# Turning the weights between the first scores, with ScalarE's plain copies in SBUF and GpSimd's residues

### What does this kernel compute?

```python
theta, phi, g = xf @ W_theta + b_theta, xf @ W_phi + b_phi, xf @ W_g + b_g   # 32 columns each
attn = jax.nn.softmax(jnp.einsum('bnf,bmf->bnm', theta, phi), axis=-1)       # 1024 x 1024 a batch
x = x + jnp.einsum('bnm,bmf->bnf', attn, g) @ W_out + b_out
...
qkv = _ln_t(t) @ W_qkv.T                      # second layer: W_qkv is 768 x 256
...
gh = relu(einsum('bsd,hd->bsh', x, gfc1_w) + gfc1_b)      # third layer: gfc1_w is 256 x 256
g = (einsum('bsh,eh->bse', gh, gfc2_w) + gfc2_b).mean(axis=1)
lng = ln_g + LN_MERGE * (tv_ln_g - ln_g).sum(axis=0)
```

### Which lines change?

In the first step `set_up(0)` to `set_up(7)` are issued ahead of the scores 4 to 11, each in the place of three filler transposes; the other scores have the filler in bank 3. ScalarE does all its roundings before the first exponential, and copies each piece that has a residue a second time, unrounded, into `w_kept`, which is the memory of `qk`, not used yet. GpSimd subtracts the rounded part from that copy, behind its addition of `b_out`. ScalarE also makes the two small copies that VectorE made. A bank is free again after ScalarE's copy (`wt_kept`). VectorE has only its seven additions left between the exponentials.

```diff
--- before.py
+++ after.py
@@ -162,6 +162,7 @@
         kv_proj = sb("kv_proj", [P, CC, C])
         numer_slots = [numer[:, 0, :], numer[:, 1, :], q_t[:, 0, :], q_t[:, 1, :]]
         numer_sum = x_t[:, 0, :]
+        w_kept = qk[:].rearrange("p t n -> p (t n)")
         xn2 = q_t[:].rearrange("p c n -> p (c n)").rearrange("p (t n) -> p t n", n=C)
         gate_hidden = val[:].rearrange("p t n -> p (t n)").rearrange("p (c n) -> p c n", n=N)
         part_a.close()
@@ -209,8 +210,8 @@
                                        for name in ("kept_hi", "kept_lo", "xc_loaded")]
         tv_loaded = [sem(f"tv_loaded{i}") for i in range(RING)]
 
-        masks_made, consts_made, wt_ready, wt_hi, wt_lo, w_out_loaded = map(
-            sem, ["masks_made", "consts_made", "wt_ready", "wt_hi", "wt_lo", "w_out_loaded"])
+        masks_made, consts_made, wt_ready, wt_hi, wt_lo, wt_kept, w_out_loaded = map(
+            sem, ["masks_made", "consts_made", "wt_ready", "wt_hi", "wt_lo", "wt_kept", "w_out_loaded"])
 
         (xt_ready, xt_act, xt_dve, proj_ready, stack_hi, stack_copied, stack_lo, bias_rows_loaded, w2_turned, b1_turned, gt_ready, g_ready, scores_ready, max_done,
          max_split, max_t_ready, max_rows, st_ready, exp_done, summed, av_ready, ao_ready, x_biased, wout_ready, x1_done) = map(sem, [
@@ -427,6 +428,14 @@
                                         ALU.add).then_inc(x_biased, 1)
 
             bias_x(0)
+
+            for i, (parts, kept) in enumerate([
+                    ((w_qkv_lo[:, c, first * P:first * P + w], w_qkv_hi[:, c, first * P:first * P + w]),
+                     w_kept[:, c * 3 * C + first * P:c * 3 * C + first * P + w])
+                    for c in range(CC) for first, w in ((0, 512), (4, 256))] + [
+                    ((gfc1_lo[:].rearrange("p c n -> p (c n)"), gfc1_hi[:].rearrange("p c n -> p (c n)")), w_kept[:, 6 * C:8 * C])]):
+                pool.wait_ge(wt_kept, i + 1)
+                nc.gpsimd.tensor_tensor(parts[0], kept, parts[1].bitcast(F32), ALU.subtract).then_inc(wt_lo, 1)
             def turned(dst, src):
 
                 return nc.gpsimd.tensor_copy(dst.rearrange("p (n q r) -> p n q r", q=8, r=16),
@@ -484,6 +493,18 @@
                 else:
                     dst, src = (w_proj_t, gfc1_hi)[i - 4][:].rearrange("p c n -> p (c n)"), ps[:, bank, :]
                 nc.scalar.activation(dst, src, ACT.Copy).then_inc(wt_hi, 1)
+                if i < 4:
+                    kept = w_kept[:, c * 3 * C + first * P:c * 3 * C + first * P + w]
+                    nc.scalar.activation(kept, src, ACT.Copy).then_inc(wt_kept, 1)
+                elif i == 5:
+                    nc.scalar.activation(w_kept[:, 6 * C:8 * C], src, ACT.Copy).then_inc(wt_kept, 1)
+
+            def small_weights():
+
+                act.wait_ge(wt_ready, 7)
+                nc.scalar.activation(gfc2_t[:].rearrange("p c n -> p (c n)"), ps[:, 6, 0:CC * EXPERTS], ACT.Copy).then_inc(wt_kept, 1)
+                act.wait_ge(wt_ready, 8)
+                nc.scalar.activation(ln_merged[:].rearrange("p a n -> p (a n)"), ps[:, 7, :], ACT.Copy).then_inc(wt_kept, 1)
 
             act.wait_ge(consts_made, 1)
 
@@ -561,8 +582,9 @@
                 if two:
                     transposed_qk(b, 1, 0)
                 if not two:
-                    for i in range(4):
+                    for i in range(6):
                         round_weights(i)
+                    small_weights()
                 if one:
                     for u in range(2 * TILES):
                         act.wait_ge(st_ready, n * 2 * TILES + u + 1)
@@ -570,8 +592,6 @@
                             act.wait_ge(summed, n * SUMS + max(1, u // 2 - 4))
                         nc.scalar.activation(numer_slots[u // 2 % 4][:, (u % 2) * HALF:(u % 2 + 1) * HALF], ps[:, u % 3, :],
                                              ACT.Exp).then_inc(exp_done, 1)
-                        if not two and u % 2 and u // 2 in (4, 5):
-                            round_weights(u // 2)
                         if two and u in (3, 11):
                             transposed_dots(b, u // 11)
                     act.wait_ge(av_ready, n + 1)
@@ -821,25 +841,6 @@
                     nc.vector.tensor_tensor(numer_sum, numer_slots[m % 4], numer_slots[0] if m == 1 else numer_sum,
                                             ALU.add).then_inc(summed, 1)
 
-            def residues_weights(pieces):
-
-                for i in pieces:
-                    bank = 4 + i % 4
-                    if i < 4:
-                        c, first, w = i // 2, 4 * (i % 2), (512, 256)[i % 2]
-                        parts, w0 = [x[:, c, first * P:first * P + w] for x in (w_qkv_lo, w_qkv_hi)], ps[:, bank, 0:w]
-                    else:
-                        parts, w0 = [x[:].rearrange("p c n -> p (c n)") for x in (gfc1_lo, gfc1_hi)], ps[:, bank, :]
-                    dve.wait_ge(wt_hi, i + 1)
-                    nc.vector.tensor_tensor(parts[0], w0, parts[1].bitcast(F32), ALU.subtract).then_inc(wt_lo, 1)
-
-            def small_weights():
-
-                dve.wait_ge(wt_ready, 7)
-                nc.vector.tensor_copy(gfc2_t[:].rearrange("p c n -> p (c n)"), ps[:, 6, 0:CC * EXPERTS]).then_inc(wt_lo, 1)
-                dve.wait_ge(wt_ready, 8)
-                nc.vector.tensor_copy(ln_merged[:].rearrange("p a n -> p (a n)"), ps[:, 7, :]).then_inc(wt_lo, 1)
-
             def dve_batches(b, n, f):
                 one, two = n is not None, b is not None
                 taken[dve_step1] = taken[dve_step2] = 0
@@ -856,12 +857,7 @@
                 if one:
                     dve_part1_rows(n)
                 if not two:
-                    residues_weights(range(4))
-                    sum_numerators(n, range(1, 6))
-                    residues_weights([5])
-                    sum_numerators(n, [6])
-                    small_weights()
-                    sum_numerators(n, [7])
+                    sum_numerators(n, range(1, TILES))
                 if two:
                     for g in range(1, CHUNKS):
                         transposed_qk(b, g)
@@ -1163,7 +1159,7 @@
                     pe.wait_ge(w_loaded, 16 * 4)
                     pe.wait_ge(masks_made, MASKS)
                 if i >= 4:
-                    pe.wait_ge(wt_lo, i - 3)
+                    pe.wait_ge(wt_kept, i - 3)
                 if i < 4:
                     c, first, blocks = i // 2, 4 * (i % 2), (4, 2)[i % 2]
                     for k in range(blocks):
@@ -1394,13 +1390,17 @@
                     if one and 1 <= t <= SCORE_TILES:
                         for u in range(2 * TILES * (t - 1) // SCORE_TILES, 2 * TILES * t // SCORE_TILES):
                             if not two:
-                                keep_busy(3 if u else 20, 7)
+                                if u == 0:
+                                    keep_busy(20, 7)
+                                elif 4 <= u < 12:
+                                    set_up(u - 4)
+                                else:
+                                    if u == 1:
+                                        pe.wait_ge(g_ready, 1)
+                                    keep_busy(3, 3)
                             scores(n, u)
                     if two and HT <= t < TILES - 1:
                         transpose_qk(b, 0, t - HT)
-                if not two:
-                    for i in range(4):
-                        set_up(i)
                 if one:
                     pe.wait_ge(max_split, n + 1)
                     tr(ps[0:STACK, 3, C:C + P], neg_max_split[:], ident[:]).then_inc(max_t_ready, 1)
@@ -1433,9 +1433,10 @@
                                       4: weighted_columns, 5: lambda: head_dots(b, 1)})
                     head_dots_by_token(b, 1)
                 elif one:
-                    softmax_block(n, {m: lambda m=m: set_up(m) for m in range(4, TILES)})
+                    softmax_block(n, {})
                     pe.wait_ge(wt_hi, 6)
-                    pe.wait_ge(wt_lo, 7)
+                    pe.wait_ge(wt_kept, 7)
+                    pe.wait_ge(wt_lo, 5)
                     pe.wait_ge(w_out_loaded, 16 * 4)
                 else:
                     pe.wait_ge(x1_done, B * TILES)
```

### What does the profiler show before the change?

How to read it: one execution, slowest core, us unless ns; L and a number is a source line. 1 busy time by engine, 2 the same in 40 slices (tenths; PEclk the granted TensorE clock), 3 DMA queues, 4 the chain that set the end, 5 groups by cost and what they waited for, 6 DMA issues and landing times.

```text
span 604.2 us, 10069 instructions
## 1 busy us (share of the span) xinstructions
PE 571.7 (95%) x3608; PEld 446.1 (74%) x3608; DVE 424.8 (70%) x1072; ACT 283.5 (47%) x519; POOL 116.7 (19%) x106
## 2 busy tenths in 40 slices
PE   5999999999999999899999989999999999999994
PEld 4847874968738688477786864447999999999993
DVE  3786766898668986789513753598569779779747
ACT  3165565355653565632654234434444444444441
POOL 3300500006000060000501000005541541541500
PEclk9998999999999999999999999998999999999998
DMA  5602200151000120000882138940202023023001
GB/s 182 235 1 84 75 1 2 50 212 35 0 0 0 63 94 0 1 1 33 219 238 100 44 139 303 415 187 2 71 2 104 21 85 104 24 81 104 30 6 69
DMA packets 18458, 51.60 MB, mean 85 GB/s; under 512 B 2765, under 2 KB 5488, under 8 KB 15353
## 3 DMA queue, kind: packets, MB, share of 16 engines
q1 hardware_dynamic: 17320, 50.94, 24.3%
q10 hardware_dynamic: 1104, 0.23, 0.2%
HBM read 37.53 MB, written 12.58 MB: 83 GB/s over the span
## 4 chain that ended last, share of the span: by engine, by line
PE 78%; DVE 12%; ACT 5%; issue 3%; DMA 1%; DVEq 0%; ACTq 0%; SPq 0%; POOL 0%
PE ps L1238 30%; PE ps L1585 15%; PE ps L1543 5%; PE ps L1495 5%; PE ps L1345 2%; PE ps L1553 2%; PE ps L1266 2%; PE ps L1470 2%; PE ps L1279 2%; PE ps L1288 2%; DVE q_t L765 2%; DVE neg_halves L783 2%; PE ps L1307 2%; DVE x_t L821 1%; DVE xn_lo L709 1%
## 5 line engine op out<-in xcount | busy, mean ns | idle before, releaser
L637 ACT ACTIVATE h_hi<-ps,b_now 128x512 fp32r<-128x512 f32 x64 | 44.1, 688 | 81.9 <-PE ps L1238 81.9
L1132 DVE TENSOR_TENSOR h_lo<-h_f,h_hi 128x512 fp32r<-128x512 f32 x64 | 47.4, 740 | 44.9 <-ACT h_f L640 44.9
L1585 PE MATMUL ps<-w_hi,h_hi 128*128 128x256 f32 x256 | 72.3, 282 | 0.6 <-issue 0.6
L1585 PE MATMUL ps<-w_hi,h_lo 128*128 128x256 f32 x256 | 72.4, 283 | 0.0
L1585 PE MATMUL ps<-w_lo,h_hi 128*128 128x256 f32 x256 | 72.4, 283 | 0.0
L460 POOL TENSOR_TENSOR xb<-xc,b_now 128x256 f32<-128x256 f32 x32 | 37.1, 1190 | 141.7 <-DVE xc L991 141.7
L783 DVE TENSOR_REDUCE neg_halves<-ps 128x1 f32<-128x512 f32 x64 | 40.0, 684 | 21.3 <-PE ps L1266 21.1
L1238 PE MATMUL ps<-xc_hi,w_hi 128*128 128x512 f32 x128 | 51.5, 403 | 0.4 <-DVE idle L980 0.4
L1585 PEld LDWEIGHTS ps<-w_hi,h_hi 128*128 128x128 f32 x256 | 48.9, 191 | 3.8 <-issue 1.0
L1238 PE MATMUL ps<-xc_lo,w_hi 128*128 128x512 f32 x128 | 51.1, 399 | 0.0
L1585 PEld LDWEIGHTS ps<-w_lo,h_hi 128*128 128x128 f32 x256 | 48.9, 191 | 2.4
(11 more groups left out here) (225 smaller groups left out, 1299.2 us busy)
## 6 DMA issues: line engine op xcount, KB each, us to landing
tv_slots<-in_L_ffn_tv_W_dram SPq DMA_DIRECT2D x13, 1024.0 KB, 7.9
xin<-in_x_dram SPq DMA_DIRECT2D x4, 1024.0 KB, 4.9
t<-in_x_dram SPq DMA_DIRECT2D x4, 1024.0 KB, 6.0
normal_t<-xn_hi SPq DMA_DIRECT2D x8, 512.0 KB, 4.0
normal_t<-xn_lo SPq DMA_DIRECT2D x8, 512.0 KB, 4.3
xc_hi<-normal_t SPq DMA_DIRECT2D x8, 512.0 KB, 4.9
xc_lo<-normal_t SPq DMA_DIRECT2D x8, 512.0 KB, 5.6
out_dram<-res SPq DMA_DIRECT2D x7, 512.0 KB, 3.5
```

The lines of the kernel that those rows point to most:

```text
L637: nc.scalar.activation(h_hi[:, j, :], ps[:, j % 2, :], ACT.Relu, bias=b1_now[:, half, j:j + 1])
L1132: nc.vector.tensor_tensor(h_lo[:, j, :], h_f32[:, j % 2, :], h_hi[:, j, :].bitcast(F32), ALU.subtract).then_inc(h_split, 1)
L1585: last = mm(ps[:, 4 + 2 * half + i // 2, (i % 2) * C:(i % 2 + 1) * C], hs[:, j, tok], ws[:, j, :], start=(j == 0 and k == 0 and i % 2 == 0 ...
```

### How fast was the old version?

| | before |
|---|---|
| median of 3 runs | 606.29 us |
| profiled execution, its own time | 606.0 us |
| its span in the trace | 604.2 us |
| TensorE busy | 571.7 us (95%) |
| VectorE busy | 424.8 us (70%) |
| ScalarE busy | 283.5 us (47%) |
| GpSimd busy | 116.7 us (19%) |
| mean granted TensorE clock | 0.991 |

### What did the forecast say?

VectorE was taken to set the first step's pace: 0.90 us won between its additions less 0.2 us for the pieces between scores gives 0.7 us, hence 605.6 us, range 604.3 to 607.3 us, with TensorE's clock the uncertain term.

### What happened to the run time?

The edit hardly moved the run time (+0.44%).

The changed kernel takes 607.97 us (median of 18 executions, 606.44 to 611.68), the kernel before 605.82 us in the same comparisons (18 executions, 604.93 to 606.37). The ratio is 1.0044, with a 95% interval of 1.0032 to 1.0057: the change costs 2.15 us. The forecast was 605.6 us, 0.7 us under the 606.29 us before, with a range from 604.3 to 607.3 us.

What follows compares the result with a forecast made beforehand.

Steps and rivals of the forecast that it cites:

- the term for GpSimd's residues: First step, on GpSimd: the residues are done long before the first product with them, so no cost was counted.
- the long product between the scores: First step, TensorE: the layer norm product in place of filler between scores VectorE waits for; 0.2 us to come through.
- the lead: First step, at the layer norm product: TensorE is by then about half a microsecond ahead of VectorE.
- the length: First step, between scores: the layer norm product takes 1.12 us where the filler takes some 0.5.
- VectorE's work between the additions: First step: gfc1 residue and two small copies leave the path before the sixth and seventh additions, 0.90 us won.
- The clock: TensorE: one more 3.4 us half-clock stretch on chain products costs 1.7 us, ending at 607.3; elsewhere up to 1.7 back.

### Why was the prediction wrong?

The forecast was 605.6 us, and 607.97 us was measured, 2.15 us over the kernel before. The step that failed is the term for GpSimd's residues, which was put at nothing, and it cost 1.67 us; a second term, the long product between the scores, was put at 0.2 us and cost 0.87.

**The main cause.** The prediction took GpSimd's residues (the subtractions that it took over from VectorE) for free, since they are done long before the first product that reads them. They aren't free to VectorE. From 27.5 to 32.6 us they subtract from SBUF to SBUF, and in that time VectorE does its three small operations on the maxima, on 8 columns, which the chain of waits goes through. In the timeline of the kernel before they are:

```profile
29.37 0.17 DVE L786 TENSOR_TENSOR neg_max<-neg_halves 128x8 f32<-128x8 f32 x1
29.57 0.17 DVE L788 CAST neg_max_split<-neg_max 128x8 fp32r<-128x8 f32 x1
29.78 0.17 DVE L790 TENSOR_TENSOR neg_max_split<-neg_max,neg_max_split 128x8 f32<-128x8 f32 x1
```

In the changed kernel the same three took 0.34, 0.65 and 1.18 us, and they end where GpSimd's operations end: the second at 31.44 us beside 31.42, the third at 32.66 beside 32.63. From the end of the maxima to the end of the third it is 2.29 us instead of 0.62, so 1.67 us more. With the residues held back until VectorE's additions are over, and TensorE's wait for them moved behind the output products, the kernel takes 605.38 us where the kernel before takes 605.46, and the three operations are back at 0.17 us each; the 0.87 us that the scores lose and the 0.89 us won between the additions, both told below, then cancel. And five useless GpSimd subtractions in the kernel before, with no other part of the change, stretch the three operations to 0.74, 0.54 and 0.96 us, make the part from the first score to the last addition 1.73 us longer and the kernel slower by a ratio of 1.0034 (1.0021 to 1.0047).

The Trainium skill, SBUF — State Buffer, section Who interferes with whom, states that a VectorE instruction with two SBUF inputs contends with a GpSimd instruction that reads SBUF, and that copies and casts can contend too when their operands allow a 2-port mode. The same page of the Trainium skill, section Summary: rules for kernel authors, adds that the second one to issue "fully blocks" until the first finishes. This case's traces agree: the held ones are two operations with two SBUF inputs and a cast from SBUF to SBUF, while the last five maxima, which read PSUM, took 3.09 us beside GpSimd's residues and 3.09 us with the residues held back.

**The product between the scores.** The prediction gave the layer norm product 0.2 us, because TensorE was thought half a microsecond ahead of VectorE by then. It cost 0.87 us: the maxima ended 11.04 us after the first score instead of 10.17. The timeline of the kernel before has these two scores about the place of the product, with three fillers between them:

```profile
24.82 0.48 PE L1266 MATMUL ps<-phi_stack,theta_stack 96*128 96x512 f32 x1
...
25.38 0.48 PE L1266 MATMUL ps<-phi_stack,theta_stack 96*128 96x512 f32 x1
```

Two readings failed. The first is the lead: the first of these scores is done at 25.30 us and VectorE comes to it at 25.66, so the lead was 0.36 us; in the changed kernel it is done at 25.77 us and VectorE takes it at 25.84. The pieces of four transposes ahead of it had used the lead up, as the scores on either side of such a piece start 0.67 us apart, and with the filler 0.56. The second is the length: the prediction set the product's 1.12 us against 0.5 for the filler, but the filler's matmuls overlap the scores, and what counts is the time from score to score. It is 1.48 us about the product (25.27 and 26.75 us), 0.92 more than about the filler. As VectorE wants a score each 0.60 us, 1.48 less 0.60 is 0.88 us, which is the loss. With the product moved behind the last score the maxima were back at 10.17.

**VectorE's work between the additions.** This step held: 0.90 us was forecast. The chain of waits of the kernel before has the first exponentials at

```profile
32.17 2.08 ACT numer L571 x4
```

In the changed kernel the first starts at 35.19 us. From the first exponential to the end of the last addition (44.38 and 46.51 us) it is 12.21 us before and 11.32 after, 0.89 less. It is 11.3 us in every trace in which VectorE has only the additions left. With the residues held back and the long product behind the last score, so with neither cost, the part from the first score to the last addition is 0.88 us shorter than in the kernel before.

**The clock.** The prediction named TensorE's clock as the way to a slower kernel, with one more stretch at half clock for up to 1.7 us. Such a stretch came in both traces of the changed kernel, around the end of TensorE's wait of 3.2 to 3.3 us for the small operations. It cost 0.31 us in one and 0.97 in the other, between the small operations and the first exponential. But it is a consequence: with 24 more filler transposes in that wait the clock stayed full there, and the kernel still took 609.16 us. The Trainium skill, TensorE: Matmul & The Clock Gate, section What's actually happening, has the two levels, the lower one for an idle TensorE and the upper one for a busy one. The first trace of the changed kernel agrees, with 0.50 granted behind the empty stretch (30 to 32 us) and 1.00 from 38 us on, after TensorE had been busy again.

**The sum.** 1.67 and 0.87 us lost and 0.89 won give 1.65 us; with 0.31 to 0.97 us from the clock it is 1.96 to 2.62, and 2.15 was measured. The sum is of two traces of the changed kernel and one of the kernel before, and the measured figure is of medians. The changed kernel's 18 executions have mean granted clocks from 0.983 to 0.991, so how much of the 2.15 us is the clock's is not shown more closely. The trace of the kernel before and the first of the changed kernel (604.2 and 604.7 us) show only 0.5 us of the loss, since the one before had 3.4 us of half clock under the output products and the other had none, which is worth 1.64 us (17.15 against 15.51 us from the last addition to the next step's first product). That isn't a gain of the change: its second trace had the stretch too, with 17.09 us.

### What carries over to other kernels?

Before work is moved to GpSimd because it is idle, look at what VectorE does in that time: here its operations with two SBUF inputs, and a cast from SBUF to SBUF, waited for the GpSimd operation under way though they had only 8 columns, and as they were on the chain, 1.67 us of waiting was the price. Place such work where VectorE reads PSUM or is idle; held back to there, the same residues cost nothing, and with the long product also behind the last score the kernel took 603.80 us beside 605.95. Where real work takes the place of filler, compare the time from one score to the next and not the durations of the rows, and add up what each piece takes from the lead.

### What was not expected of the hardware?

- Three operations on 8 columns took up to 1.24 us, seven times their 0.17 us, beside GpSimd operations of 0.71 to 1.28 us, and each ended within some 0.03 us of the end of one of these.
- Filler meant to keep the clock up can stand on the chain once it is down: 11 transposes took 2.51 us at half clock, 1.36 at full, ahead of the first transposed score.
- From the last addition to the next step's first product the same instructions took 15.5, 17.1 or 18.7 us, with none, 3.4 or 6.8 us at half clock, and TensorE's wait for the last addition, ahead of them, does not tell which: it was 0.65 us in the kernel before (17.1 us), and 1.08 us in traces with 15.5, 17.1 and 18.7 us. Two profiles can differ by more than the effect that is looked for.
